# Last stage of a transformer layer: layer norm of first result plus ratio times second, summed in SBUF

## What was changed

The layer norm of g0·a + g1·b with eps equals that of a + (g1/g0)·b with eps/g0². The ratio and the scaled eps are made once for all tokens, in three added VectorE instructions during the expert stage, in the place of the two gates. ScalarE's weighing goes. VectorE adds ratio times the second result to the first in place, in SBUF (`yp[:, 0]`), where before one operand and the result were in PSUM. GpSimd adds the scaled eps in place of a constant.

```diff
+        eps_of, ratio = gates[:, 0, :], gates[:, 1, :]
...
+        sum_of = lambda t: yp[:, 0, ds(t * D, D)]
...
-            def weigh(q, k):
-                act.wait_ge(s_yp[k], 32)
...
-                    nc.scalar.activation(moe_of(k, m), yp[:, 0, ds(t * D, D)],
-                                         ACT.Identity, scale=gates[:, 0, ds(t, 1)]).then_inc(s_o1, 1)
-            run_steps(act, NT // M, [(0, weigh), (2, norm4)], 8)
+            run_steps(act, NT // M, [(0, norm4)], 8)
...
             def combine(q, k):
                 b = k % 2
+                v.wait_ge(s_yp[k], 32)
                 for m in range(M):
-                    v.wait_ge(s_o1, q * M + m // 2 * 2 + 2)
-                    nc.vector.scalar_tensor_tensor(
-                        moe_of(k, m), yp[:, 1, ds((q * M + m) * D, D)],
-                        gates[:, 1, ds(q * M + m, 1)], moe_of(k, m),
-                        ALU.mult, ALU.add).then_inc(s_o2, 1)
+                    t = q * M + m
+                    nc.vector.scalar_tensor_tensor(sum_of(t), yp[:, 1, ds(t * D, D)], ratio[:, ds(t, 1)],
+                                                   sum_of(t), ALU.mult, ALU.add).then_inc(s_o2, 1)
...
-                    nc.vector.bn_stats(st4[:, b, m, :], moe_of(k, m)).then_inc(s_st4, 1)
+                    nc.vector.bn_stats(st4[:, b, m, :], sum_of(q * M + m)).then_inc(s_st4, 1)
...
-                nc.gpsimd.tensor_tensor(ve4[:, k], mv4[:, k, :, 1], pair(epss), ALU.add) \
+                nc.gpsimd.tensor_tensor(ve4[:, k], mv4[:, k, :, 1], eps_of[:, ds(q * M, M)], ALU.add) \
...
+                jop(V_.reciprocal(gr, gates[:, 0, :]))
+                jop(V_.tensor_tensor(ratio, ratio, gr, ALU.mult), last=False)
+                jop(V_.scalar_tensor_tensor(eps_of, gr, LN_EPS, gr, ALU.mult, ALU.mult))
```

More of the change, by code:

```diff
@@ L303, in build @@
         M = 4
-        moe_banks = [psT, psA, psB, psC]
-        moe_of = lambda k, m: moe_banks[k % 4][m // 2][:, (m % 2) * D:(m % 2 + 1) * D]
+        sum_of = lambda t: yp[:, 0, ds(t * D, D)]
         s_yp = [sem(f"results_loaded{n}") for n in range(8)]
-        (s_o1, s_o2, s_st4, s_mv4, s_ve4, s_rs4, s_neg4, s_nm4, s_nrm, s_fin) = (sem(n) for n in (
-            "first_weighed", "results_added", "ln4_stats", "ln4_moments", "ln4_var_eps",
+        (s_o2, s_st4, s_mv4, s_ve4, s_rs4, s_neg4, s_nm4, s_nrm, s_fin) = (sem(n) for n in (
+            "results_added", "ln4_stats", "ln4_moments", "ln4_var_eps",
             "ln4_rstd", "ln4_neg_mean", "ln4_shift", "ln4_normed", "final_ready"))
@@ L475, in norm4 @@
                 for m in range(M):
-                    mv = nc.scalar.activation(nrm[:, k % 2, m * D:(m + 1) * D], moe_of(k, m),
+                    mv = nc.scalar.activation(nrm[:, k % 2, m * D:(m + 1) * D], sum_of(q * M + m),
                                               ACT.Identity, bias=nm4[:, k % 2, m:m + 1],
@@ L568, in combine @@
                 b = k % 2
+                v.wait_ge(s_yp[k], 32)
                 for m in range(M):
-                    v.wait_ge(s_o1, q * M + m // 2 * 2 + 2)
-                    nc.vector.scalar_tensor_tensor(
-                        moe_of(k, m), yp[:, 1, ds((q * M + m) * D, D)],
-                        gates[:, 1, ds(q * M + m, 1)], moe_of(k, m),
-                        ALU.mult, ALU.add).then_inc(s_o2, 1)
+                    t = q * M + m
+                    nc.vector.scalar_tensor_tensor(sum_of(t), yp[:, 1, ds(t * D, D)], ratio[:, ds(t, 1)],
+                                                   sum_of(t), ALU.mult, ALU.add).then_inc(s_o2, 1)
+                need(v, s_mv4, q * M - M)
                 for m in range(M):
-                    apart(v, (s_mv4, q * M - M),
-                          (s_o2, q * M + m + 1))
-                    nc.vector.bn_stats(st4[:, b, m, :], moe_of(k, m)).then_inc(s_st4, 1)
+                    v.wait_ge(s_o2, q * M + m + 1)
+                    nc.vector.bn_stats(st4[:, b, m, :], sum_of(q * M + m)).then_inc(s_st4, 1)
                 apart(v, (s_nm4, q - 1),
```

## The program it belongs to

```python
raw_gate = softmax(einsum('btd,de->bte', x, gate))
topk_scores, topk_idx = top_k(raw_gate, 2)
gate_topk = mask * raw_gate
gate_topk = gate_topk / maximum(gate_topk.sum(-1, keepdims=True), 1e-12)
...
out = einsum('bte,betd->btd', gate_topk, expert_out)
...
x = x + _layernorm(_L0_ffn_ref(...))      # (v - mean) / sqrt(var + 1e-5)
```

## Baseline

| | |
|---|---|
| median of 3 runs | 643.99 us |
| profiled execution | 643.43 us, span 641.6 us |
| first loads of `yp` issued | 595.66 us |
| last `finish` starts | 634.34 us, lasts 1.22 us |
| VectorE busy, 605 to 625 us | 4.90, 4.74, 4.87, 4.87 of each 5 us |
| GpSimd busy, 605 to 625 us | 3.06, 4.86, 4.18, 4.71 of each 5 us |
| ScalarE busy, 605 to 625 us | 3.93, 5.00, 5.00, 5.00 of each 5 us |
| share of the DMA engines, 605 to 625 us | 0.99, 0.92, 0.99, 1.00 |

### Profiler output for the unedited kernel

The page is one execution under the profiler, slowest core; times in us unless marked ns, Lnnn a source line. Parts: engine busy times, 40 slices in busy tenths (PEclk is TensorE's granted clock), DMA queues, the critical chain, the costliest instruction groups (busy, mean ns, idle before and its releaser), DMA issues.

```text
span 641.6 us, 13500 instructions
## 1 busy us (share of the span) xinstructions
PE 520.7 (81%) x3792; PEld 488.0 (76%) x3793; DVE 466.3 (73%) x1055; ACT 331.4 (52%) x637; POOL 344.5 (54%) x370
## 2 busy tenths in 40 slices
PE   8999899999999677778305999999999999996000
PEld 3779699999998667777204999999999999996000
DVE  6488997989898989782383776676676676773593
ACT  1652444444544332322213867677677777772493
POOL 2114674688888888787770133434334344344194
PEclk9999999999999888877555999999999999999555
DMA  9436111121222122212293223223232232321893
GB/s 319 68 66 167 34 35 34 34 67 67 67 67 67 66 67 67 66 67 67 75 234 120 68 68 100 84 81 97 69 97 81 83 98 66 98 65 61 322 339 133
DMA packets 38907, 63.02 MB, mean 98 GB/s; under 512 B 9389, under 2 KB 27696, under 8 KB 38224
## 3 DMA queue, kind: packets, MB, share of 16 engines
q1 hardware_dynamic: 30240, 42.23, 22.2%
q0 software_dynamic: 6816, 18.69, 8.7%
q10 hardware_dynamic: 1808, 1.58, 1.1%
HBM read 34.12 MB, written 26.83 MB: 95 GB/s over the span
## 4 chain that ended last, share of the span: by engine, by line
PE 55%; POOL 17%; issue 9%; DVE 3%; DMA 3%; ACT 1%; SPq 0%; DVEq 0%; POOLq 0%; ACTq 0%
PE psC L1466 10%; POOL wval L711 7%; PE psC L686 6%; PE psC L691 6%; PE psC L687 6%; POOL rows_in L849 5%; PE psA L668 3%; PE psA L669 3%; PE psA L670 3%; PE psB L670 3%; PE psB L668 3%; PE psB L669 3%; PE psT L637 3%; PE psA L1437 2%; PE psT L1500 1%
## 5 line engine op out<-in xcount | busy, mean ns | idle before, releaser
L596 POOL DMA_INDIRECT rows_back<-ysb,K x78 | 92.9, 1191 | 164.6 <-DVE K L540 148.1
L1466 PE MATMUL psC<-con,wval 128*128 128x128 f32 x896 | 117.5, 294 | 23.9 <-POOL wval L711 23.9
L1466 PEld LDWEIGHTS psC<-con,wval 128*128 128x128 f32 x896 | 114.3, 210 | 26.5 <-issue 26.3
L711 POOL TENSOR_TENSOR wval<-fw,V 128x1792 f32<-128x1792 f32 x32 | 103.1, 3244 | 16.7 <-DVE fw L1035 13.3
L849 POOL DMA_INDIRECT rows_in<-Q,slots x64 | 66.8, 1043 | 24.9 <-issue 24.6
L686 PE MATMUL psC<-w2l,hTh 128*128 x312 | 77.3, 281 | 0.9 <-issue 0.9
L687 PE MATMUL psC<-w2h,hTh 128*128 x312 | 77.1, 280 | 0.0
L521 DVE TENSOR_TENSOR w1l<-w1r,w1h 128x1024 fp32r<-128x1024 f32 x39 | 47.8, 1225 | 30.7 <-issue 29.8
L983 DVE TENSOR_TENSOR prod<-psB,K 128x1792 f32<-128x1792 f32 x32 | 64.3, 2014 | 1.9 <-ACT psB L1318 0.9
L995 DVE TENSOR_REDUCE raw<-prod 128x112 f32<-128x1792 f32 x32 | 63.2, 1999 | 0.0
L686 PEld LDWEIGHTS psC<-w2l,hTh 128*128 128x128 f32 x312 | 58.8, 188 | 1.1 <-issue 1.1
(11 more groups left out here) (209 smaller groups left out, 1256.6 us busy)
## 6 DMA issues: line engine op xcount, KB each, us to landing
xg<-rows_in SPq DMA_DIRECT2D x39, 258.0 KB, 2.8
yp<-rows_back SPq DMA_DIRECT2D x16, 512.0 KB, 5.1
xs<-in_x SPq DMA_DIRECT2D x4, 1024.0 KB, 11.2
w1r<-in_w SPq DMA_DIRECT2D x8, 512.0 KB, 3.6
w2r<-in_w SPq DMA_DIRECT2D x8, 512.0 KB
out_x<-fin SPq DMA_DIRECT2D x8, 512.0 KB, 3.3
rows_in<-fill SPq DMA_DIRECT2D x11, 258.0 KB, 5.0
rows_back<-ysb,K POOLq DMA_INDIRECT x78, 2.7
```

The source lines that it names most:

```text
L596: nc.gpsimd.indirect_dma_start(rows_back, bass.IndirectOffsetOnAxis(ap=xid[:, k, b:b + 1], axis=0), ysb[:, k, b, :], None).then_inc(s_yst[ ...
L711: return on.tensor_tensor(wval[:, c, lo * D:hi * D].rearrange("p (a d) -> p a d", d=DH), fw[:, c, lo * H:hi * H].rearrange("p (a o) -> p a ...
L1466: mm = nc.tensor.matmul(psW[:, (i * C + c) * P:(i * C + c + 1) * P], wval[:, c, w * D + i * P:w * D + (i + 1) * P], ident, start=(w == 0), ...
```

## Forecast, written ahead of the run

VectorE, nearly gapless in the last stage, was taken as the bound: five rounds of 5.6 us and three of 4.45 us make 41.4 us from first data, ending 6 us later; forecast 649.5 us, range 642 to 655.5 us.

## On the chip

The edit cost 0.64% of the run time.

| | before | after |
|---|---|---|
| median time of 19 runs | 643.37 us | 647.76 us |
| ratio of times | 1 | 1.0064 (95% interval 1.0051 to 1.0077) |
| span of the profiled execution | 641.6 us | 644.4 us |
| first data lands | 600.12 us | 599.40 us |
| last `finish` ends | 635.56 us | 638.31 us |

The ratio is worth 4.1 us (0.0064 x 643.4), with an interval of 3.3 to 5.0 us. In the profiled pair the last stage is 38.91 - 35.44 = 3.47 us longer; their spans differ by 2.8 us only, since the first data of this execution after the change landed 0.7 us earlier. (The first load of `yp` before the change was issued at 594.79 us; 595.66 us in the table of the time before is a later one.)

A forecast was written before the change was run, and what follows sets the result against it.

The forecast's parts named there:

- What the change takes off: Start of the last stage, first round: VectorE no longer waits for ScalarE's weighing, 0.91 us off the path.
- No faster sums from SBUF: Last stage, VectorE's sums: two SBUF inputs make them no faster, four sums stay near 1.65 us.
- The two engines exclude each other: Last stage: VectorE sums with two SBUF inputs and GpSimd instructions reading SBUF block each other, whichever comes first; 6 us later.
- All of GpSimd's work excludes the sums: Last stage, round with GpSimd's add: factors 1.61 us, add 2.35 us and sums 1.65 us run in turn, 5.6 us.
- Five such rounds and three of 4.45 us: Whole last stage: five rounds with GpSimd's add at 5.6 us, three with VectorE's at 4.45 us, 41.4 us together.
- The added instructions lie off the path: Expert stage: the three added instructions are off the path; no time was set for them.

## Review

### Why the prediction was nearly right, and where it missed

The main cause of the slowdown: a sum with both inputs in SBUF cannot run while GpSimd's residual add of 2.35 us runs. In four of the eight rounds the sums took 2.44 to 2.84 us instead of 1.64 us, 4.39 us together; the start without ScalarE's weighing gave back 0.91 us. The difference, 3.48 us, accounts for the 3.47 us by which the last stage grew; the timed ratio of 1.0064 is 4.1 us (3.3 to 5.0). With the first result copied to PSUM, and all the new arithmetic kept, the kernel took the time of before (ratio 0.9997); with the old arithmetic and only the sums moved to SBUF it took 1.0080 of it; and with the changed kernel's sums read from SBUF but written to PSUM the ratio stayed at 1.0064, so it is the two inputs that count, and not the place of the result.

- **What the change takes off: right.** The forecast was 0.91 us, by which ScalarE's weighing delayed VectorE's first sum. VectorE now starts 0.02 us after the data, and the kernel with the sums in SBUF but with the weighing has a last stage 0.97 us longer than the changed kernel.
- **No faster sums from SBUF: right.** It was drawn from subtractions of 512 numbers, 682 ns with both inputs in SBUF and 683 ns with one in PSUM. The median sum takes 479 ns from SBUF and took 481 to 488 ns before.
- **The two engines exclude each other: right, and in the direction that no row had shown.** The rows before showed GpSimd waiting for VectorE (an addition of four numbers took 1.09 us instead of 0.20 us beside VectorE's residual add). The forecast took it that VectorE waits for GpSimd as well; the trace after shows it, with a sum of 1655 ns beside an add.
- **All of GpSimd's work excludes the sums: wrong.** This step gave 1.61 + 2.35 + 1.65 = 5.6 us for a round with an add of GpSimd. The measured round is 4.59 us. The sums ran at their usual pace beside GpSimd's small instructions, and these only grew, by 0.68 us in a round, where the forecast put the two one after the other, 1.65 us.
- **Five such rounds and three of 4.45 us: wrong too.** The forecast let each of GpSimd's five adds hold up a round of sums. Only four rounds were held up: GpSimd's fifth add starts at 634.65 us, after the last sums. The stage was forecast at 41.4 us from first data to the end of the last add, and took 38.9 us. That it came so near is in part luck: the eight rounds of sums took 32.6 us (three of 3.35 to 3.39 us before the first add, four of 4.19 to 4.58 us, one of 4.52 us with VectorE's own add), and 6.3 us of factors, norm and adds followed without sums, which the forecast did not set apart. So the forecast of 6 us more was 3.5 us in this stage, and 649.5 us was 647.76 us; the wide range of 642 to 655.5 us covered the difference.
- **The added instructions lie off the path: right.** With them, and the sums in PSUM, the kernel took 643.72 us against 643.88 us before.

Where a held-up round's time comes from can be read from the traces. Before, VectorE's sums and statistics alone came around every 3.39 us (611.19 to 614.58 us), and GpSimd's round with an add took 3.91 us, which the sums did not have to follow. Now they must wait for the end of each add, which ties VectorE to GpSimd's round, and that round has grown from 3.91 to 4.59 us because the sums then meet GpSimd's small instructions. By this estimate about 0.5 us (3.91 - 3.39) of the 1.2 us lost in such a round is the tie and 0.7 us (4.59 - 3.91) the longer round; no run took the two apart. With all adds on VectorE the small instructions were as long as in the changed kernel, but GpSimd had about 1.5 us to spare in a round, and the ratio to the kernel before was 1.0050 with the new sums against 1.0048 with the old ones: without the add on GpSimd nothing is lost that these runs can measure.

### What to carry to other kernels

Before an operand of a VectorE instruction is moved from PSUM to SBUF, look at what GpSimd does beside it: if the instruction then has two SBUF inputs, a GpSimd instruction over SBUF tensors can hold it up, as the add over 128x1024 did here. The removal of ScalarE's work here (11.9 us less busy) bought 0.9 us against 4.4 us of such waits. A row in which a tiny instruction takes many times its usual duration, and ends with another engine's instruction, is the sign to look for. Where such a pair must run side by side, an operand left in PSUM avoids it, as ScalarE's plain copy did here at no measurable cost.

### What the hardware showed that was not expected

- The exclusion is not the same for all GpSimd instructions. The add of 128x1024 held VectorE's sums until it ended, but the power of 128x4 (`rs`, 1.01 us before) did not hold them: four sums that ran on while it did took 1.64 us, and it grew to 1.25 to 1.28 us. The Trainium skill, "SBUF — State Buffer", section "SBUF: two separate sides", says that whichever of the two starts first has the shared ports for the whole instruction and the other blocks. The trace agrees for the add of 2.35 us and not for the power, and the measurement decides.
- GpSimd's small instructions are not held until four back-to-back sums have ended. `ve`, `neg` and `rs` (a sum, a product and a power of 128x4) took 0.14 to 0.25 us longer beside the sums, less than one sum of 479 ns, and not the 1.64 us of four.
- ScalarE's norm took 588 ns an instruction with its input in SBUF, and 564 to 580 ns (by tile) with it in PSUM in the kernel before.
